# Depthwise convolution: from one full-array matmul per tap and channel group to four 32x32 tiles on the diagonal, with bands laid out by the host

## The chip, the cores and the metric

The kernel runs on one core of one Trainium2 chip. The metric is device time in microseconds, from one launch to the end. Before the change the median of three runs was 1256.08 us (1255.40 to 1256.44).

## What is computed

Four blocks run one after the other on x of shape (4, 32, 32, 128). Only the beginning of the first one matters here: the input is normalised per group of four channels (in the kernel, with the statistics over 4096 elements), goes through a 7x7 depthwise convolution with SAME padding, a ReLU and a batch norm, and then into an attention.

```
y = lax.conv_general_dilated(x, kern, window_strides=(1, 1), padding='SAME',
                             dimension_numbers=('NHWC', 'HWIO', 'NHWC'), feature_group_count=c)
y = jax.nn.relu(y)
y = (y - bn_mean) * (bn_gamma / jnp.sqrt(bn_var + BN_EPS)) + bn_beta
q = jnp.einsum('bhwc,cd->bhwd', y, wq) ...        # attention, a 3x3 convolution, linear attention,
                                                  # two expert layers and a second attention follow
```

## The kernel before, in words

The whole kernel is written by hand: every block has one program per engine, and semaphores order them. `depthwise_conv` is the first block. Its data lie with a partition for (channel quarter r, image column w): partition 32 r + w, four quarters of 32 partitions. On the free axis are the batch, the channel within the quarter and the image row h.

- SyncE loads x in two halves (line 195), then the taps, then small weights and `resid` (line 207).
- The convolution along w is done as a matmul with a banded 32x32 matrix, the one along h by shifting the moving operand. One full 128x128 matmul does four channels at once, one of each quarter: its weights are block diagonal, with four banded 32x32 blocks and zeros between. The tile `conv_taps` [128, 32, 128, 7] keeps these weights with the tap index d innermost, so the 128 weights of one matmul, `taps[:, c, :, d]`, lie 7 floats (28 bytes) apart.
- The zeros of `conv_taps` are written by GpSimd (lines 220 to 222, parts 0 and 2) and ScalarE (lines 281 to 284, parts 1 and 3), 7168 floats per partition and part. After each part is zeroed, SyncE writes the four bands into it (line 203, 16 transfers of 224 KB).
- VectorE takes the statistics (lines 250 and 253), TensorE averages them over partitions (lines 295 and 297), VectorE normalises into `conv_xn` (line 269, 32 instructions in the order in which the channels are needed).
- TensorE then runs 32 channels x 7 taps = 224 source matmuls (line 304), each with 128 moving columns (4 images x 32 rows). In fp32 each is executed as two passes, so the profile counts 448 MATMUL and 448 LDWEIGHTS. They accumulate over the seven taps into PSUM: bank c // 4, columns c % 4 * 128.
- The end of this block is a barrier: in the next one, `attention0`, VectorE transposes the eight banks (line 469), applies ReLU and batch norm (lines 473 and 475), and TensorE projects (line 384).

Three later places are used for comparison. Line 424 is a full 128x128 fp32 matmul with contiguous weights. Line 1193 is one with 72 moving columns. Line 1902, in the second attention, writes the output of head h to partitions 32 h to 32 h + 31, so four consecutive fp32 matmuls use four column tiles of the array (128 rows by 32 columns each) and write different partitions of one PSUM bank:

```
for kb in piece(qi, i):
    for h in range(HEADS):
        n = qi * HEADS + h
        rows = slice(32 * h, 32 * h + 32)
        mm = t.matmul(OUT[qi % 2][rows], val[:, kb, rows], turnedT(n)[:, place(n, kb)],
                      start=(kb == 0), stop=(kb == qi))
```

Line 1598 turns expert gates with matmuls that have only 8 weight columns.

Of the kernel before, what the change touches and what calls it, by code (L numbers as in the profile page):

```python
# [21 lines left out]
P = 128  # L22
# [133 lines left out]
def depthwise_conv(k, y, ctx):  # L156
# [7 lines left out]
    PARTS, EACH = 4, 8  # L164
    xc = k.sb("conv_x", [P, B, 32, H], ctx=ctx)
    xn = k.sb("conv_xn", [P, B, 32, PADDED], ctx=ctx)
    taps = k.sb("conv_taps", [P, 32, P, TAPS], ctx=ctx)
    zero = k.sb("conv_zero", [P, 1], ctx=ctx)
# [9 lines left out]
    taps_zeroed = [sem(f"a_taps_zeroed{i}") for i in range(PARTS)]  # L178
# [11 lines left out]
    with nc.Block() as block:  # L190
        @block.sync
        def _(sp):
            for i in range(2):
                some = slice(i * B // 2, i * B // 2 + B // 2)
                sp.dma_start(xc[:, some], a["x_conv"][:, some]).then_inc(x_loaded[i], 16)
            length = a["taps"].shape[1]
            for i in range(PARTS):
                sp.wait_ge(taps_zeroed[i], 1)
                for r in range(4):
                    windows = bass.AP(a["taps"].tensor, (32 * r + EACH * i) * length,  # L200
                                      [[TAPS, 32], [length, EACH], [1, W * TAPS]])
                    band = taps[32 * r:32 * r + 32, EACH * i:EACH * i + EACH, 32 * r:32 * r + 32]
                    sp.dma_start(band.rearrange("p c w d -> p c (w d)"), windows).then_inc(taps_loaded[i], 16)
            sp.dma_start(bn[:], a["bn"]).then_inc(bn_loaded, 16)
            for dst, src in k.attn_pairs:
                sp.dma_start(dst, src).then_inc(k.attn_loaded, 16)
            sp.dma_start(k.resid[:], a["x_tok"]).then_inc(k.resid_loaded, 16)

        @block.gpsimd
        def _(pool):  # L210
            g = nc.gpsimd
            g.memset(k.group_mean[:], 0.0).then_inc(zeroed, 1)
            g.memset(zero[:], 0.0).then_inc(zeroed, 1)
            g.memset(xn[:, :, :, 0:3], 0.0).then_inc(zeroed, 1)
            g.memset(xn[:, :, :, 3 + H:PADDED], 0.0).then_inc(zeroed, 1)
            pool.wait_ge(zeroed, 4)
            for r in range(4):
                g.memset(k.group_mean[32 * r:32 * r + 32, 32 * r:32 * r + 32], 1.0 / 4096).then_inc(zeroed, 1)
            pool.wait_ge(zeroed, 8)
            for i in (0, 2):  # L220
                part = taps[:, EACH * i:EACH * i + EACH].rearrange("p c w d -> p (c w d)")
                g.memset(part, 0.0).then_inc(taps_zeroed[i], 1)

# [21 lines left out]
        def _(dve):  # L245
# [19 lines left out]
            dve.wait_ge(zeroed, 4)  # L265
# [12 lines left out]
        @block.scalar  # L278
        def _(act):
            s = nc.scalar  # L280
            act.wait_ge(zeroed, 4)
            for i in (1, 3):
                part = taps[:, EACH * i:EACH * i + EACH].rearrange("p c w d -> p (c w d)")
                s.copy(part, zero[:].to_broadcast([P, EACH * P * TAPS])).then_inc(taps_zeroed[i], 1)
            act.wait_ge(averaged, 2)
            s.activation(root[:], ps[:, 1, 0:32], ACT.Sqrt, bias=EPS, scale=float(EACH_PART)).then_inc(rooted, 1)
            act.wait_ge(bn_loaded, 16)
            s.activation(bn_s[:, 0:1], bn[:, 3:4], ACT.Sqrt, bias=EPS).then_inc(rooted, 1)

        @block.tensor  # L290
        def _(pe):
            t = nc.tensor
            pe.wait_ge(zeroed, 8)
# [1772 lines left out]
def layout(np, x, L0_conv_dw_kernel, L0_conv_bn_gamma, L0_conv_bn_beta, L0_conv_bn_mean, L0_conv_bn_var, L0_conv_wq,  # L2066
# [5 lines left out]
    taps = np.zeros((C, 2 * W, TAPS), f)  # L2072
    taps[:, W - 4:W + 3] = np.transpose(L0_conv_dw_kernel[:, ::-1, :, 0], (2, 1, 0))
# [7 lines left out]
    for r in (0, 2):  # L2081
# [9 lines left out]
        "x_conv": np.transpose(x.reshape(B, H, W, 4, 32)[:, :, ::-1], (3, 2, 0, 4, 1)).reshape(P, B, 32, H),  # L2091
        "x_tok": np.transpose(x.reshape(B, H, M, 4, C), (3, 1, 2, 0, 4)).reshape(P, M, B, C),
        "taps": taps.reshape(C, 2 * W * TAPS),
# [28 lines left out]
```

## Time and profile before

| | before |
|---|---|
| median of three runs | 1256.08 us (1255.40 to 1256.44) |
| span of the profiled execution | 1250.6 us |
| TensorE matmul busy | 1037.1 us, 83% |
| TensorE weight load busy | 839.5 us, 67% |
| VectorE busy | 800.4 us, 64% |
| line 304, matmuls | 448 passes, 103.7 us busy, mean 395 ns |
| line 304, weight loads | 448, 103.5 us busy, mean 326 ns |
| mean granted TensorE clock | 0.902 of full speed |

The profile shows one execution. Its span runs from the first to the last instruction; the measured times lie 5.5 us above it. Matmuls are pipelined, so their mean duration is longer than the distance from one to the next: 448 passes of 395 ns fill 103.7 us, one every 231 ns. "PE" is the matmul side of TensorE, "PEld" its weight load, "SPq" the queue of SyncE that issues transfers. The granted clock is 1.00 at 2.4 GHz and 0.50 at 1.2 GHz.

### The profile page before, as it was taken

How to read it: one execution, taken by the hardware profiler on the slowest of the kernel's cores; microseconds unless marked ns; L12 is line 12 of the kernel's file. 1: busy time of each engine (PE TensorE's matmuls, PEld its weight loads, DVE VectorE, ACT ScalarE, POOL GpSimd, SP SyncE). 2: the span in 40 equal slices, each digit the busy share in tenths (PEclk: the TensorE clock that was granted, in tenths of full speed). 3: DMA queues.
4: the chain of work that ended last, by engine and by line, in shares of the span. 5: the costliest groups of instructions: out<-in, count | busy, mean ns of one | idle time of the engine just before them, and what ended most of it. 6: DMA issues, size and time to landing. Idle time of an engine off the chain costs nothing. (4 is left out here: it accounts for less than half of the span.)

```text
span 1250.6 us, 21287 instructions
## 1 busy us (share of the span) xinstructions
PE 1037.1 (83%) x6617; PEld 839.5 (67%) x6618; DVE 800.4 (64%) x1968; ACT 645.5 (52%) x1468; POOL 276.9 (22%) x291
## 2 busy tenths in 40 slices
PE   4999599999554638999998069999999965999998
PEld 4998388778443538888787056766666643787785
DVE  5000856666866667444443578787878865798997
ACT  4000234434343320544454378686877764888886
POOL 5000760000331016777776321000000000000000
PEclk9999799999785765999999569999999977999999
DMA  9000330000000020111112510000000003744740
GB/s 252 9 1 15 129 117 3 0 0 1 0 1 1 1 67 3 50 51 52 50 50 47 136 70 2 2 0 0 0 0 0 0 1 73 131 87 101 114 87 18
DMA packets 35901, 53.86 MB, mean 43 GB/s; under 512 B 4322, under 2 KB 22130, under 8 KB 35208
## 3 DMA queue, kind: packets, MB, share of 16 engines
q1 hardware_dynamic: 31240, 43.75, 15.0%
q0 software_dynamic: 4608, 9.45, 2.7%
q8 instruction: 27, 0.44, 0.1%
q14 instruction: 26, 0.21, 0.1%
HBM read 44.14 MB, written 9.04 MB: 43 GB/s over the span
## 5 line engine op out<-in xcount | busy, mean ns | idle before, releaser
L1947 DVE TENSOR_REDUCE f_neg_max<-psum 128x1 f32<-128x128 f32 (+7 forms) x128 | 95.6, 752 | 16.5 <-PE psum L1875 15.3
L304 PE MATMUL psum<-conv_xn,conv_taps 128*128 128x128 f32 x448 | 103.7, 395 | 1.9 <-DVE conv_xn L269 1.9
L304 PEld LDWEIGHTS psum<-conv_xn,conv_taps 128*128 128x128 f32 x448 | 103.5, 326 | 2.0 <-DVE conv_xn L269 2.0
L938 PE MATMUL psum<-ident,y 128*128 128x128 f32 x128 | 33.0, 408 | 85.1 <-ACT y L898 84.3
L1649 ACT ACTIVATE e_hid<-psum,f_b 128x512 f32<-128x512 f32 x128 | 87.7, 691 | 30.4 <-PE psum L88 28.6
L2003 ACT ACTIVATE f_prob<-psum,f_neg_max 128x128 f32<-128x128 f32 (+7 forms) x128 | 95.2, 745 | 12.9 <-DVE f_neg_max L1947 11.1
L1889 PE MATMUL psum<-ident,f_prob 128*128 128x128 f32 x576 | 89.9, 284 | 12.0 <-ACT f_prob L2003 9.8
L1717 DVE TENSOR_TENSOR e_weighted<-e_hid,e_gate_all 128x512 f32<-128x512 f32 x128 | 87.5, 684 | 11.1 <-DMA e_gate_all<-gate_rows 11.1
L1449 DVE TENSOR_TENSOR e_hid<-e_gate,psum 128x342 f32<-128x342 f32 x72 | 36.8, 511 | 80.3 <-ACT e_gate L1403 78.7
L938 PEld LDWEIGHTS psum<-ident,y 128*128 128x128 f32 x128 | 21.7, 205 | 96.8 <-ACT y L898 96.3
L1310 POOL DMA_INDIRECT y_rows<-e_y_out,e_scatter_to x72 | 71.2, 989 | 28.6 <-issue 19.8
L1408 ACT COPY e_hidT<-psum 128x128 f32<-128x128 f32 (+1 forms) x216 | 42.7, 270 | 67.2 <-PE psum L1351 67.1
L1306 POOL DMA_INDIRECT e_x_in<-x_rows,e_gather_from x72 | 70.0, 972 | 26.7 <-issue 21.6
L1889 PEld LDWEIGHTS psum<-ident,f_prob 128*128 128x128 f32 x576 | 62.8, 143 | 18.7 <-issue 10.5
L570 ACT ACTIVATE b_prob<-psum,b_neg_max 128x1024 f32<-128x1024 f32 x32 | 35.7, 1115 | 70.9 <-DVE b_neg_max L509 70.9
L1873 PE MATMUL psum<-f_k,f_q 128*128 128x512 f32 (+2 forms) x192 | 68.9, 419 | 0.0
L1359 PE MATMUL psum<-w,e_hidT 128*128 (+1 forms) x432 | 65.8, 288 | 1.8 <-ACT e_hidT L1408 1.5
L558 ACT ACTIVATE b_kT_hi<-psum 128x512 fp32r<-128x512 f32 x8 | 4.8, 598 | 117.7 <-PE psum L384 117.7
L469 DVE STREAM_TRANSPOSE y<-psum 128x1024 f32<-128x1024 f32 x4 | 4.6, 1216 | 94.1 <-PEq L190 94.1
L424 PE MATMUL psum<-b_probT,b_val 128*128 128x128 f32 x512 | 62.5, 275 | 0.2 <-ACT b_attT L583 0.2
L1359 PEld LDWEIGHTS psum<-w,e_hidT 128*128 128x128 f32 (+1 forms) x432 | 53.6, 190 | 12.1 <-issue 9.0
L424 PEld LDWEIGHTS psum<-b_probT,b_val 128*128 128x128 f32 x512 | 59.9, 192 | 1.8 <-issue 1.8
(381 smaller groups left out, 2798.0 us busy)
## 6 DMA issues: line engine op xcount, KB each, us to landing
e_gate_all<-gate_rows SPq DMA_DIRECT2D x16, 1024.0 KB, 12.0
conv_taps<-in_taps SPq DMA_DIRECT2D x16, 224.0 KB, 6.5
b_stage<-in_w SPq DMA_DIRECT2D x4, 684.0 KB, 4.7
conv_x<-in_x_conv SPq DMA_DIRECT2D x2, 1024.0 KB, 6.1
resid<-in_x_tok SPq DMA_DIRECT2D x1, 2048.0 KB, 10.6
x_rows<-y SPq DMA_DIRECT2D x1, 2048.0 KB, 8.7
e_xT_hi<-y_rows SPq DMA_DIRECT2D x4, 512.0 KB, 7.0
e_xT_lo<-y_rows SPq DMA_DIRECT2D x4, 512.0 KB, 7.3
```

The costliest lines, as they stand in the source:

```text
L304: t.matmul(ps[:, c // 4, c % 4 * P:c % 4 * P + P], taps[:, c, :, d], xn[:, :, c, d:d + H], start=(d == 0), stop=(d == TAPS - 1))
L424: mm = t.matmul(OUT, val[:, kb], probT[m % 2][:, kb], start=(kb == 0), stop=(kb == 7))
L938: mm = t.transpose(ps[:, m, b * P:b * P + P], xh[:, m * B + b], k.ident[:])
L1306: g.indirect_dma_start(x_in[i % 4][:], None, x_rows, bass.IndirectOffsetOnAxis(gather_from[:, i:i + 1], 0)).then_inc(gathered[i % 4], 16)
L1310: g.indirect_dma_start(y_rows, bass.IndirectOffsetOnAxis(scatter_to[:, i - LAG:i - LAG + 1], 0), y_out[(i - LAG) % 4][:], None).then_inc(s ...
L1359: mm = t.matmul(Y[j % 2], hidT[0:n, c], k.w2[0:n, c, bass.ds(e, 1)].rearrange("p e c -> p (e c)"), start=(c == 0), stop=(c == len(cs) - 1))
L1649: s.activation(hid[n % HID][:], ps[:, n % 4], ACT.Gelu, bias=k.f1_b[:, n:n + 1]).then_inc(hid_taken, 1)
L1717: v.tensor_tensor(weighted[n % RING][:], hid[n % HID][:], gate_all[parity][:, e], ALU.mult).then_inc(multiplied, 1)
L1873: t.matmul(into, qk[0][h][:, qi * P:qi * P + P], qk[1][h][:, some], start=True, stop=(keys > lo + 512), skip_group_check=True)
L1889: mm = t.transpose(TR[:, place(n, kb)], prob[n % 4][:, kb * P:kb * P + P], k.ident[:])
L1947: v.tensor_reduce(neg_max[:, n:n + 1], sc(n), AX.X, ALU.max, negate=True).then_inc(max_ready, 1)
L2003: s.activation(prob[n % 4][:, 0:(n // HEADS + 1) * P], sc(n), ACT.Exp, bias=neg_max[:, n:n + 1], accum_out=total[:, n:n + 1]).then_inc(pro ...
```

## The change

Each 128x128 block-diagonal matmul is replaced by four matmuls with 32x32 weights, one for each quarter r: rows 32 r to 32 r + 31 of weights and moving data, output partitions 32 r to 32 r + 31 of the same PSUM bank and columns. These are the four tiles on the diagonal of the array. The source matmuls become 32 x 7 x 4 = 896. The weights of a tile are `taps[rows, c, d]`, 32 contiguous floats. The tile shrinks from [128, 32, 128, 7] to [128, 32, 7, 32]. The host writes the bands, zeros included, so GpSimd and ScalarE no longer zero anything of it; SyncE loads the taps in 8 transfers of 3584 bytes per partition (459 KB each), with no wait before them. The x input is no longer mirrored along w. TensorE waits for `normed` and for the taps once every four channels.

```diff
-    PARTS, EACH = 4, 8
+    PARTS, EACH = 8, 4
...
-    taps = k.sb("conv_taps", [P, 32, P, TAPS], ctx=ctx)
-    zero = k.sb("conv_zero", [P, 1], ctx=ctx)
+    taps = k.sb("conv_taps", [P, 32, TAPS, W], ctx=ctx)
...
-            length = a["taps"].shape[1]
             for i in range(PARTS):
-                sp.wait_ge(taps_zeroed[i], 1)
-                for r in range(4):
-                    windows = bass.AP(a["taps"].tensor, (32 * r + EACH * i) * length,
-                                      [[TAPS, 32], [length, EACH], [1, W * TAPS]])
-                    band = taps[32 * r:32 * r + 32, EACH * i:EACH * i + EACH, 32 * r:32 * r + 32]
-                    sp.dma_start(band.rearrange("p c w d -> p c (w d)"), windows).then_inc(taps_loaded[i], 16)
+                some = slice(i * EACH, i * EACH + EACH)
+                sp.dma_start(taps[:, some], a["taps"][:, some]).then_inc(taps_loaded[i], 16)
...
-            for i in (0, 2):
-                part = taps[:, EACH * i:EACH * i + EACH].rearrange("p c w d -> p (c w d)")
-                g.memset(part, 0.0).then_inc(taps_zeroed[i], 1)
...
-            for i in (1, 3):
-                part = taps[:, EACH * i:EACH * i + EACH].rearrange("p c w d -> p (c w d)")
-                s.copy(part, zero[:].to_broadcast([P, EACH * P * TAPS])).then_inc(taps_zeroed[i], 1)
...
             for c in range(32):
-                if c % 4 == 0:
-                    pe.wait_ge(normed, c + 4)
                 if c % EACH == 0:
-                    pe.wait_ge(taps_loaded[c // EACH], 64)
+                    pe.wait_ge(normed, c + B)
+                    pe.wait_ge(taps_loaded[c // EACH], 16)
                 for d in range(TAPS):
-                    t.matmul(ps[:, c // 4, c % 4 * P:c % 4 * P + P], taps[:, c, :, d], xn[:, :, c, d:d + H],
-                                    start=(d == 0), stop=(d == TAPS - 1))
+                    for r in range(4):
+                        rows = slice(32 * r, 32 * r + 32)
+                        t.matmul(ps[rows, c // 4, c % 4 * P:c % 4 * P + P], taps[rows, c, d],
+                                 xn[rows, :, c, d:d + H], start=(d == 0), stop=(d == TAPS - 1))
...
-    taps = np.zeros((C, 2 * W, TAPS), f)
-    taps[:, W - 4:W + 3] = np.transpose(L0_conv_dw_kernel[:, ::-1, :, 0], (2, 1, 0))
+    taps = np.zeros((4, W, 32, TAPS, W), f)
+    kern = np.transpose(L0_conv_dw_kernel[:, :, :, 0], (2, 0, 1)).reshape(4, 32, TAPS, TAPS)
+    for to in range(W):
+        for at in range(max(to - 3, 0), min(to + 4, W)):
+            taps[:, at, :, :, to] = kern[:, :, :, at - to + 3]
```

## Rows read from the trace of the kernel before

**Rows 1.** Windows; columns: stretch, length, busy us (instructions) of each engine, PEclk, DMA.

```profile
core 0: us, PE busy (x) PEld busy (x) DVE busy (x) ACT busy (x) POOL busy (x), PEclk, DMA share, GB/s
18.20:122.10 103.90, 103.71 (x448) 103.52 (x448) 7.53 (x31) 0.20 (x1) 1.11 (x3) 1.00 0.15 40
122.10:131.80 9.70, 0.00 (x0) 0.00 (x0) 9.47 (x7) 0.00 (x0) 5.33 (x3) 0.70 0.43 145
```

**Rows 2.** Timeline, first 137 us; columns: start us, length us, what, [idle before, releaser].

```profile
5.88 3.19 DVE L250 BATCH_NORM_STATS2 conv_parts<-conv_x 128x6 f32<-128x128 f32 x16 [5.88 <-DMA conv_x<-in_x_conv]
...
10.06 3.15 DVE L250 BATCH_NORM_STATS2 conv_parts<-conv_x 128x6 f32<-128x128 f32 x16
...
14.43 0.61 PE L295 MATMUL psum<-conv_mv,group_mean 128*128 128x32 f32 x2 [14.43 <-DVE conv_mv L253]
...
17.06 8.35 DVE L269 TENSOR_SCALAR conv_xn<-conv_x,conv_mean,conv_inv 128x128 f32<-128x128 f32 x32
...
18.28 15.51 PE L304 MATMUL psum<-conv_xn,conv_taps 128*128 128x128 f32 x66 [1.88 <-DVE conv_xn L269]
...
122.29 4.64 DVE L469 STREAM_TRANSPOSE y<-psum 128x1024 f32<-128x1024 f32 x4 [94.06 <-PEq L190]
...
131.87 3.75 PE L384 MATMUL psum<-y,wq 128*128 128x512 f32 x4 [9.87 <-DVE y L475]
```

**Rows 3.** Line 304, stretches 18.2:23.4 and 60:90; duration ns min/median/max, first and last start.

```profile
L304 PEld LDWEIGHTS psum<-conv_xn,conv_taps x23: 308/327/329, 18.3 to 23.3; 128*128 128x128 f32 x23
L304 PE MATMUL psum<-conv_xn,conv_taps x22: 429/437/602, 18.3 to 23.3; 128*128 128x128 f32 x22
...
L304 PE MATMUL psum<-conv_xn,conv_taps x132: 388/392/400, 59.7 to 90.0; 128*128 128x128 f32 x132
L304 PEld LDWEIGHTS psum<-conv_xn,conv_taps x131: 324/327/331, 59.8 to 89.9; 128*128 128x128 f32 x131
```

**Rows 4.** Lines 1193 and 424 (160:161.2), contiguous weights; windows over 1193 and 1902.

```profile
L1193 PEld LDWEIGHTS psum<-e_block_hot,e_lane_hot x128: 286/333/333, 466.9 to 493.9; 128*128 128x128 f32 x128
L1193 PE MATMUL psum<-e_block_hot,e_lane_hot x128: 421/421/487, 466.9 to 494.0; 128*128 128x72 f32 x128
...
L424 PE MATMUL psum<-b_probT,b_val x13: 275/275/275, 159.8 to 161.2; 128*128 128x128 f32 x13
L424 PEld LDWEIGHTS psum<-b_probT,b_val x13: 192/192/192, 159.8 to 161.2; 128*128 128x128 f32 x13
...
467.00:494.00 27.00, 27.00 (x127) 27.00 (x128) 22.78 (x94) 0.00 (x0) 21.37 (x31) 0.50 0.00 1
890.50:893.90 3.40, 3.40 (x23) 2.19 (x22) 2.77 (x8) 2.94 (x11) 0.00 (x0) 0.51 0.00 0
```

**Rows 5.** Line 1902, four column tiles: timeline at 801.62, whole span, 893:893.9 alone.

```profile
801.62 1.94 PE L1902 MATMUL psum<-f_probT,f_val 128*32 128x128 f32 x62
...
L1902 PE MATMUL psum<-f_probT,f_val x1152: 272/273/423, 762.1 to 1000.5; 128*32 128x128 f32 x192
...
L1902 PE MATMUL psum<-f_probT,f_val x8: 421/422/423, 893.2 to 893.4; 128*32 128x128 f32 x8
```

**Rows 6.** Tile conv_x, landings; the page's transfers: KB each, us to landing.

```profile
DMA to landing us min/median/max: 5.1/6.1/7.1
...
b_stage<-in_router SPq DMA_DIRECT2D x1, 64.0 KB, 1.7
```

**Rows 7.** Windows while x is loaded and while the taps are; last column GB/s.

```profile
1.66:5.88 4.22, 0.00 (x0) 0.00 (x0) 0.00 (x0) 4.21 (x2) 3.94 (x6) 1.00 0.95 347
9.20:17.00 7.80, 1.24 (x4) 1.00 (x4) 6.02 (x52) 6.60 (x3) 7.46 (x12) 1.00 1.03 216
```

**Rows 8.** DMA queues, stretch 30:122: packets, MB, share of 16 engines.

```profile
q8 instruction: 3, 0.05, 0.2%
```

**Rows 9.** Line 1598, 8 weight columns: timeline, then windows of all engines.

```profile
1043.05 5.70 PE L1598 MATMUL psum<-ident,e_gates 128*8 128x128 f32 x28 [5.46 <-DVE e_gates L1701]
...
1044.10:1047.40 3.30, 3.30 (x17) 1.48 (x16) 0.00 (x0) 2.30 (x4) 0.00 (x0) 0.50 0.05 12
1047.60:1049.50 1.90, 1.58 (x12) 0.67 (x11) 0.00 (x0) 1.76 (x4) 0.00 (x0) 1.00 0.76 163
```

More of the change, by code:

```diff
@@ L177, in depthwise_conv @@
     x_loaded, bn_loaded = [sem(f"a_x_loaded{i}") for i in range(2)], sem("a_bn_loaded")
-    taps_zeroed = [sem(f"a_taps_zeroed{i}") for i in range(PARTS)]
     taps_loaded = [sem(f"a_taps_loaded{i}") for i in range(PARTS)]
@@ L212, in _ @@
             g.memset(k.group_mean[:], 0.0).then_inc(zeroed, 1)
-            g.memset(zero[:], 0.0).then_inc(zeroed, 1)
             g.memset(xn[:, :, :, 0:3], 0.0).then_inc(zeroed, 1)
             g.memset(xn[:, :, :, 3 + H:PADDED], 0.0).then_inc(zeroed, 1)
-            pool.wait_ge(zeroed, 4)
+            pool.wait_ge(zeroed, 3)
             for r in range(4):
                 g.memset(k.group_mean[32 * r:32 * r + 32, 32 * r:32 * r + 32], 1.0 / 4096).then_inc(zeroed, 1)
-            pool.wait_ge(zeroed, 8)
-            for i in (0, 2):
-                part = taps[:, EACH * i:EACH * i + EACH].rearrange("p c w d -> p (c w d)")
-                g.memset(part, 0.0).then_inc(taps_zeroed[i], 1)
+            pool.wait_ge(zeroed, 7)
             g.memset(k.all_mean[:], 1.0 / P).then_inc(consts, 1)
@@ L264, in _ @@
             dve.wait_ge(inverted, 1)
-            dve.wait_ge(zeroed, 4)
+            dve.wait_ge(zeroed, 3)
             for g in range(8):
@@ L280, in _ @@
             s = nc.scalar
-            act.wait_ge(zeroed, 4)
-            for i in (1, 3):
-                part = taps[:, EACH * i:EACH * i + EACH].rearrange("p c w d -> p (c w d)")
-                s.copy(part, zero[:].to_broadcast([P, EACH * P * TAPS])).then_inc(taps_zeroed[i], 1)
             act.wait_ge(averaged, 2)
@@ L292, in _ @@
             t = nc.tensor
-            pe.wait_ge(zeroed, 8)
+            pe.wait_ge(zeroed, 7)
             pe.wait_ge(agreed, 32)
@@ L2090, in layout @@
     return {
-        "x_conv": np.transpose(x.reshape(B, H, W, 4, 32)[:, :, ::-1], (3, 2, 0, 4, 1)).reshape(P, B, 32, H),
+        "x_conv": np.transpose(x.reshape(B, H, W, 4, 32), (3, 2, 0, 4, 1)).reshape(P, B, 32, H),
         "x_tok": np.transpose(x.reshape(B, H, M, 4, C), (3, 1, 2, 0, 4)).reshape(P, M, B, C),
-        "taps": taps.reshape(C, 2 * W * TAPS),
+        "taps": taps.reshape(P, 32, TAPS, W),
         "bn": np.stack([L0_conv_bn_gamma, L0_conv_bn_beta, L0_conv_bn_mean, L0_conv_bn_var], 1),
```

## Prediction

> **What bounds the kernel now.** I read the windows first, to see where the convolution lies and who works beside it. From 18.2 to 122.1 us TensorE is busy 103.7 of 103.9 us with the 448 passes of line 304, its weight load just as long, and everything else rests: 7.5 us of VectorE at the start, 1.1 us of GpSimd [rows 1]. The timeline gives the order around it: x arrives at 5.88, statistics until 14.4, normalisation from 17.06, first matmul at 18.28, and only after the last one, at 122.29, VectorE's transposes, which wait behind the block's barrier [rows 2]. So whatever TensorE saves in this stretch comes off the end one for one, and nothing else can: the taps and their zeroing are not what the first matmul waits for, the normalisation is.
>
> Then I asked why a pass takes 103.7 / 448 = 231 ns. The rows of line 304 in two stretches show it. Its weight load takes 327 ns early and late alike, while its matmul takes 437 ns in the first 5.1 us and 392 ns later [rows 3]. I read the first stretch as the 1.2 GHz level: line 1193, at a granted 0.50, has weight loads of 333 ns with contiguous weights, line 424 at full clock 192 ns [rows 4], so a contiguous load follows the clock and that of line 304 does not. The distance between passes does not change with the clock either: 22 passes in 5.1 us are 232 ns each, 132 in 30.3 us are 230 ns [rows 3]. Against that, full-array passes with contiguous weights and the same 128 moving columns come every 1.4 us / 12.5 = 112 ns [rows 4]. What line 304 waits for is the read of its weights, 28 bytes apart.
>
> **The change part by part.**
>
> *The passes.* 896 source matmuls in fp32 are 1792 passes with 32 rows and 32 columns, in 448 groups of four, one for each quarter. No row shows tiles on the diagonal. The nearest is line 1902: four column tiles, fp32, 128 moving columns, contiguous 32-float weights, one PSUM bank, the same order in the code. 62 records (16 groups of four, two records are missing) take 1.94 us, of which the last pass's own 0.27 us is a tail; the starts span 1.67 us, over 15 intervals 0.111 us per group, the first interval a little longer [rows 5]. I take 0.110 us per group at full clock. At a granted 0.5 [rows 4] a pass of the same kind lasts 422 ns in place of 273 [rows 5], and line 1193 comes every 27.1 / 127 = 213 ns [rows 4]; I take 0.213 us per group.
>
> *The sum.* The block still starts cold. Let the clock rise after 5.2 us as now: 5.2 / 0.213 = 24 groups. The other 424 take 424 x 0.110 = 46.6 us, the last tail 0.2 us: 52.0 us in place of 103.7, 51.7 less. Note what this says: contiguous weights in the full array would give 448 x 0.112 = 50 us as well. The gain is from the layout; four tiles only carry it without slowing it, since each stands for a quarter of one old pass.
>
> *Waits in the loop.* Four channels are 28 groups, 3.1 us; VectorE gives the four normalised pieces for them in 8.35 / 8 = 1.04 us [rows 2]. It stays ahead, though the margin was 6.5 us per step before. Queued behind such a wait are only matmuls of the same loop.
>
> *The taps.* 3.67 MB as before, but issued from 1.7 us on, right behind x. x moves at 347 GB/s, the old taps in 896-byte pieces at 216 [rows 7]. The two halves of x land 5.1 and 7.1 us after issue [rows 6], at 5.9 and 8.3 us: 2.4 us apart for issues 0.4 us apart, so one SyncE transfer is served ahead of the next. Then 3.67 MB at 216 to 347 GB/s are there by 19 to 25 us and the first eighth by 10.4 us, well before 18.28; the last eighth is needed some 24 us after that. If the taps took a share of x's rate all the same, x's second half has 10.06 - 8.3 = 1.8 us of slack on VectorE [rows 2, 6]; half the rate for 2.4 us costs at most 0.6 us, and up to 3 us if the first half suffers as well. I take 0.
>
> *The zeroing.* It ends before line 304 starts and nothing on the path waits for it, so its removal is worth 0. GpSimd's constants and ScalarE's table load move into the first 10 us; VectorE's statistics run beside GpSimd now as well, so I price that at 0, with 0.5 us either way. The small loads and `resid` sit on SyncE behind the taps. They land no later than now and are first needed in the next block, which starts at about 71 us.
>
> *After the barrier.* Transposes, batch norm and the first projection wait 9.7 us at a falling clock [rows 1]; the clock falls in that gap in either kernel, so the tail moves as a whole. Where the clock's steps fall against it may change: 2 us either way.
>
> Profiled span 1250.6 - 51.7 = 1198.9 us; the median lies 5.5 us above the span, 1256.1 - 51.7 = 1204.4 us.
>
> **The rivals.**
>
> *The clock stays low, 1248 us.* Each tile uses a sixteenth of the array, four together a quarter. If that does not raise the clock, 448 x 0.213 = 95.4 us, 8.3 less than now. For it: line 1193 keeps TensorE busy for 27 us and is granted 0.50 all that time [rows 4]. Against it: line 1598, whose weights have 8 columns, ran at 0.50 from 1043 on, one pass after the other, and the clock rose to 1.00 around 1047.5 with nothing else on TensorE [rows 9]. So 8 weight columns did not keep it down there; weights of few rows are not shown.
>
> *The tiles of the diagonal do not overlap, about 1352 us.* This is the slower side. Four column tiles share all rows; the new tiles share neither rows nor columns but one PSUM bank. If a bank can be written by one row tile at a time, each pass takes the time of one alone: 5.2 us for 24 passes and 1768 x 0.110 = 194.5 us, 199.7 in place of 103.7, 96 us more. It turns at 103.7 / 1792 = 58 ns per pass. The Trainium skill states this rule, in "TensorEngine Tiling (Array Packing)", Restrictions and Gotchas: different row tiles cannot access the same PSUM bank at once. No row here has several row tiles; line 1902 has four tiles in one bank on different partitions without harm [rows 5], as the new ones are, so I give it a small chance.
>
> *Only two passes overlap, about 1254 us.* The two passes of one source matmul use the same tile and follow each other. If the order is strict, the second pass of one tile runs beside the first of the next, and each source matmul costs 0.110 us: 24 passes' worth cold, then about 884 x 0.110 + 5.2 = 102 us, 2 less than now. Line 1902 has the same order and 62 passes in 1.94 us, 27 ns each [rows 5], which such an order cannot reach. The skill's "TensorE: Matmul & The Clock Gate", Part 3, has matmuls strictly in program order in start and end; by it this would be the outcome, and the row speaks for queues that run apart by tile.
>
> *Instructions do not arrive fast enough, up to 1228 us.* 3584 instructions in 52 us are four times as many as before. Three instruction packets served some 800 instructions of TensorE in 92 us [rows 8], about one for 265; the new loop needs 14, one every 3.8 us. The shortest small transfer of the trace lands in 1.7 us [rows 6]. Hidden, as now, it costs nothing; shown in full, 14 x 1.7 = 24 us. Line 1902 has shown this pace only for 1.9 us at a time.
>
> *It does not do what it says, 1256 us.* If the moving operand with its runs of 32 floats, not the weights, sets the 231 ns, a group takes 231 ns still. The weight load that ignores the clock speaks against it [rows 3].
>
> **How the numbers follow.** Forecast 0.62; slow instruction supply 0.12; low clock 0.10; tiles not overlapping 0.07; moving operand 0.05; pairs 0.04. The forecast's own bounds are 1200 (107 ns per group, an earlier rise of the clock, 2 us of luck behind the barrier) and 1210 (x later by 3 us, a later rise of the clock). The range 1200 to 1250 takes in the supply and clock cases as well, and leaves out the last three, 0.16, and a little at the lower edge. About 0.2%, 2.5 us, is what a measurement of this kernel can tell from no change. Faster by more: 0.62 + 0.12 + 0.10 and half of the pairs, with a little off for the edges, 0.85. Same: 0.05 and the other half of the pairs, 0.07. Slower: 0.08.
>
> **What would show it.** Right: 1792 passes of line 304's successor in about 52 us, from about 18.3 to 70.3; weight loads near 110 ns and matmuls near 273 after the first 5 us (422 in them), each wait for `normed` short. Wrong in the clock: 0.50 in the windows from 25 to 70 us. Wrong in the overlap: one pass every 110 ns. Pairs: 55 ns. Supply: gaps of 1 to 2 us, once in 256 instructions or so. x delayed: the first statistics after 6 us, or a gap before the second sixteen.

## The result and the profile after

The changed kernel takes 1204.35 us (median of 4 runs, 1202.93 to 1205.98); the kernel before took 1256.26 us (1255.40 to 1257.06) on the same chip. The ratio is 0.9595, interval 0.9583 to 0.9607: 4.0% faster. The forecast was 1204.4 us.

The page of the kernel after, its first lines and the queue that brings instructions:

```profile
span 1201.2 us, 23965 instructions
PE 986.6 (82%) x7961; PEld 788.0 (66%) x7962; DVE 802.0 (67%) x1968; ACT 631.3 (53%) x1465; POOL 263.8 (22%) x288
...
q8 instruction: 37, 0.61, 0.2%
```

The timeline of the same execution (start us, length us, what, [idle before, releaser]) answers to [rows 2]; the convolution's matmuls are on line 289 now:

```profile
6.00 3.19 DVE L238 BATCH_NORM_STATS2 conv_parts<-conv_x 128x6 f32<-128x128 f32 x16 [6.00 <-DMA conv_x<-in_x_conv]
...
10.17 3.16 DVE L238 BATCH_NORM_STATS2 conv_parts<-conv_x 128x6 f32<-128x128 f32 x16
...
17.18 8.29 DVE L257 TENSOR_SCALAR conv_xn<-conv_x,conv_mean,conv_inv 128x128 f32<-128x128 f32 x32
...
18.35 51.99 PE L289 MATMUL psum<-conv_xn,conv_taps 32*32 32x128 f32 x1792 [1.82 <-DVE conv_xn L257]
...
54.69 6.99 PEld L289 LDWEIGHTS psum<-conv_xn,conv_taps 32*32 32x32 f32 x255 [0.27 <-issue]
61.88 8.19 PEld L289 LDWEIGHTS psum<-conv_xn,conv_taps 32*32 32x32 f32 x297 [0.20 <-issue]
70.64 4.64 DVE L454 STREAM_TRANSPOSE y<-psum 128x1024 f32<-128x1024 f32 x4 [44.90 <-PEq L188]
```

x lands 0.1 us later than before, the first matmul starts 0.07 us later, and 1792 passes then run for 51.99 us with no break on the matmul side, in place of 448 in 103.71 [rows 1]. Everything up to 18.3 us stood still; the transposes behind the barrier start at 70.64 in place of 122.29.

The windows over the block (columns as in [rows 1]; the number in brackets counts passes) and the durations of line 289 (ns, min/median/max, as in [rows 3]):

```profile
18.35:22.50 4.15, 4.15 (x80) 3.75 (x84) 4.15 (x17) 0.07 (x1) 0.00 (x0) 1.00 0.94 395
22.50:54.00 31.50, 31.50 (x1152) 31.46 (x1148) 3.20 (x14) 0.00 (x0) 0.00 (x0) 1.00 0.03 10
54.00:63.00 9.00, 9.00 (x323) 8.52 (x315) 0.00 (x0) 0.00 (x0) 0.00 (x0) 1.00 0.02 5
...
L289 PEld LDWEIGHTS psum<-conv_xn,conv_taps x1792: 101/103/173, 18.3 to 70.0; 32*32 32x32 f32 x200
L289 PE MATMUL psum<-conv_xn,conv_taps x1792: 264/267/417, 18.3 to 70.1; 32*32 32x128 f32 x200
```

Eighty passes, 20 groups, come in the first 4.15 us (0.21 us each); then 1152 passes, 288 groups, in 31.5 us: 0.109 us each. The weight load is 103 ns in place of 327 [rows 3]. The clock column reads 1.00 in the first window too, as it did before; passes of 417 ns there are the 1.2 GHz level, since line 1902 takes 422 at a granted 0.51 [rows 5]. Their durations and distances, not the column, are the witness for the level wherever "slow" passes are counted below. By that measure the clock is up from 22.5 us, a little earlier than before, where the 437 ns passes reach 23.3 [rows 3].

### The profile page after: what moved, and what is told of

It is laid out like the page before. It is cut to its first block and busy times, and to the rows that moved or that the text cites. A ratio compares the mean times of both kernels' runs of the same rounds, so it can differ in the third digit from the quotient of the medians.

```text
span 1201.2 us, 23965 instructions
## 1 busy us (share of the span) xinstructions
PE 986.6 (82%) x7961; PEld 788.0 (66%) x7962; DVE 802.0 (67%) x1968; ACT 631.3 (53%) x1465; POOL 263.8 (22%) x288
## 5 line engine op out<-in xcount | busy, mean ns | idle before, releaser
L1702 DVE TENSOR_TENSOR e_weighted<-e_hid,e_gate_all 128x512 f32<-128x512 f32 x128 | 87.6, 685 | 11.3 <-DMA e_gate_all<-gate_rows 11.3
L923 PEld LDWEIGHTS psum<-ident,y 128*128 128x128 f32 x128 | 21.8, 206 | 96.5 <-ACT y L883 95.8
L1874 PEld LDWEIGHTS psum<-ident,f_prob 128*128 128x128 f32 x576 | 63.2, 144 | 18.3 <-issue 10.5
L1938 DVE COPY f_probT<-psum 128x384 f32<-128x384 f32 (+3 forms) x96 | 54.9, 572 | 8.5 <-PE psum L1874 8.3
L1994 ACT COPY f_probT<-psum 128x384 f32<-128x384 f32 (+3 forms) x96 | 44.1, 459 | 28.8 <-PE psum L1874 27.6
L1384 ACT CAST e_x_hi<-psum 128x128 fp32r<-128x128 f32 x72 | 19.1, 265 | 76.0 <-PE psum L1322 73.7
L494 DVE TENSOR_REDUCE b_neg_max<-psum 128x1 f32<-128x1024 f32 x32 | 39.1, 1222 | 28.9 <-PE psum L88 28.9
```

What stands on the lines that cost most here:

```text
L1702: v.tensor_tensor(weighted[n % RING][:], hid[n % HID][:], gate_all[parity][:, e], ALU.mult).then_inc(multiplied, 1)
L1874: mm = t.transpose(TR[:, place(n, kb)], prob[n % 4][:, kb * P:kb * P + P], k.ident[:])
```

## What was tested

Three questions were left by a total that fits. Is it the contiguous weights or the four tiles that bring the gain? How near is the loop to the rivals, which did not show? And what could be had beyond it? In the table the block is the time from the convolution's first matmul to the end of its last; "slow" counts passes at the 1.2 GHz level. Runs with an interval were compared with the kernel before on the same chip, whose median there lay between 1253.5 and 1256.3 us.

| kernel | us | ratio to before (95%) | block us | slow |
|---|---|---|---|---|
| before, another execution | 1254.21 | | 103.71 | 19 |
| after | 1204.35 | 0.9583 to 0.9607 | 51.99 | 72 |
| full array, contiguous | 1203.22 | 0.9563 to 0.9595 | 53.10 | 26 |
| tiles, weights 28 bytes apart | 1204.87 | one run | 52.14 | 48 |
| tap loop innermost | 1425.13 | one run | 274.97 | all |
| the same, 128 rows | 1298.81 | one run | 147.81 | 22 |
| sixteen tiles | 1204.05 | 0.9571 to 0.9603 | 52.08 | 1181 |
| after, kept warm | 1204.17 | 0.9588 to 0.9620 | 53.18 | 4 |
| full array, kept warm | 1201.34 | 0.9561 to 0.9599 | 50.31 | 0 |
| tiles of 64 | 1183.02 | 0.9419 to 0.9451 | 32.44 | 157 |
| tiles of 64, kept warm | 1181.77 | 0.9409 to 0.9441 | 30.44 | 59 |
| tiles of 64, `resid` later | 1175.38 | 0.9356 to 0.9391 | 28.78 | 56 |
| the same, kept warm | 1176.75 | 0.9368 to 0.9399 | 28.55 | 20 |

### Layout or tiles

The first kernel keeps full-array matmuls, 448 passes, and gives them contiguous weights:

```diff
+            flat_taps = taps[:].rearrange("p c d w -> p (c d w)")
...
+                    pe.wait_ge(taps_loaded[min(c // EACH + 1, PARTS - 1)], 16)
...
-                    for r in range(4):
-                        rows = slice(32 * r, 32 * r + 32)
-                        t.matmul(ps[rows, c // 4, c % 4 * P:c % 4 * P + P], taps[rows, c, d],
-                                 xn[rows, :, c, d:d + H], start=(d == 0), stop=(d == TAPS - 1))
+                    at = min((c * TAPS + d) * W, 32 * TAPS * W - P)
+                    t.matmul(ps[:, c // 4, c % 4 * P:c % 4 * P + P], flat_taps[:, at:at + P],
+                             xn[:, :, c, d:d + H], start=(d == 0), stop=(d == TAPS - 1))
```

> The layout alone: 224 source matmuls (448 passes) of the full 128x128 array as before, but their 128 weights lie side by side. The weights are 128 neighbouring floats of the new tile, so the convolution's values are not the reference's; number, shape and order of everything else are those of the changed kernel. Theory 1 (the 28-byte step of the weights cost the time, tiles add nothing): about 4.2 us at the lower clock with 213 ns a pass, then 428 passes at 110 to 112 ns, 52 us in all, time within 3 us of the changed kernel, near 1204. Rival (four tiles working at once are what is faster, or the moving operand with its runs of 32 floats set the old pace): passes still every 231 ns, 103.7 us in all, near 1256.

The second keeps the four tiles and puts the taps back into the old order, `d` innermost, so that the 32 weights of a row stand 28 bytes apart:

```diff
-    taps = k.sb("conv_taps", [P, 32, TAPS, W], ctx=ctx)
+    taps = k.sb("conv_taps", [P, 32, W, TAPS], ctx=ctx)
...
-                        t.matmul(ps[rows, c // 4, c % 4 * P:c % 4 * P + P], taps[rows, c, d],
+                        t.matmul(ps[rows, c // 4, c % 4 * P:c % 4 * P + P], taps[rows, c, :, d],
```

> The tiles alone: four 32x32 tiles as in the changed kernel, but the 32 weights of each are again 28 bytes apart. The old full load of 128 such weights took 231 ns, 1.8 ns each, so 32 of them take 58 ns. If the four tiles' loads follow one another, a group of four passes takes 4 x 58 = 231 ns and the time is that of before, about 1256. If each tile's weights are read beside the others', 58 ns hides behind the 110 ns of the moving columns and the time stays near 1204: then tiles would also have cured the step, by another way than the layout. I expect the second, at 0.6, because in the changed kernel the four loads of a group are issued within some 10 ns of each other and each lasts 103 ns all the same.

Durations of the convolution's line, the full array first, the strided tiles second (ns, min/median/max):

```profile
L290 PEld LDWEIGHTS psum<-conv_xn,conv_taps x448: 187/189/334, 18.3 to 71.0; 128*128 128x128 f32 x150
L290 PE MATMUL psum<-conv_xn,conv_taps x448: 271/273/583, 18.3 to 71.1; 128*128 128x128 f32 x150
```

```profile
L289 PEld LDWEIGHTS psum<-conv_xn,conv_taps x1792: 128/130/168, 18.4 to 70.1; 32*32 32x32 f32 x200
L289 PE MATMUL psum<-conv_xn,conv_taps x1792: 264/267/422, 18.4 to 70.2; 32*32 32x128 f32 x200
```

Either half alone is enough. Contiguous weights bring the full array from 231 to 112 ns per pass: 1203.22 us, as good as the change. Tiles with the old spacing come just as fast, 1204.87 us: a load of 32 columns takes 130 ns spaced (58 were expected) and 103 contiguous. Four loads of 130 ns fall into every 110 ns, so they run side by side, and even the spaced ones do not slow the groups. What was slow before was spaced weights 128 wide, and each half of the change takes one of the two away.

### Where the rivals would have been real

One kernel swaps the two inner loops, so that the fourteen passes of a tile follow each other:

```diff
-                for d in range(TAPS):
-                    for r in range(4):
+                for r in range(4):
+                    for d in range(TAPS):
```

> The changed kernel with the two inner loops swapped: all seven taps (14 passes) of one tile, then the next tile. Same instructions, other order. If a pass only has to wait for its own tile and those behind it can pass by, the tiles still overlap and the block takes 52 us (time near 1204). If passes start in the order of the program, 14 passes of one tile must go one by one and only the borders between tiles overlap: 448 + 1344 x about (13/14) in all, 1792 x 110 ns x 13/14 = 183 us plus the cold start, block about 185 us, time near 1338. I expect the second at 0.7: the changed kernel's passes of one source matmul follow each other in the program and still overlap with those of the other tiles, which asks for a few places to wait in, not for 14.

Windows and durations of that kernel, far into the block:

```profile
60.00:165.00 105.00, 105.00 (x690) 85.35 (x688) 0.00 (x0) 0.00 (x0) 0.00 (x0) 1.00 0.00 1
...
L289 PE MATMUL psum<-conv_xn,conv_taps x1792: 416/416/417, 18.3 to 292.9; 32*32 32x128 f32 x200
```

It takes 1425.13 us, 169 more than before and 87 more than the slower outcome that was expected. Two of the prediction's rivals are at work in it. The order: the 1792 passes have only 1284 distinct starts, 214 ns apart. That is 10 for each tile's 14 passes, where the expectation had 13: about four passes overlap with the next tile's, the others wait for the tile that they share. So tiles run beside each other only as far as the source order brings them within a few passes of one another. And the clock: every pass takes 416 ns, from the first to the last of 275 us, with TensorE busy throughout. The clock column says 1.00 here too, but duration and distance are those of line 1193 and of line 1902 at a granted 0.50 or 0.51 [rows 4, 5]: by them the clock never rose, which the expectation had not reckoned with.

The next kernel has the same order, with all 128 rows in each tile's weights and moving data:

```diff
-                        t.matmul(ps[rows, c // 4, c % 4 * P:c % 4 * P + P], taps[rows, c, d],
-                                 xn[rows, :, c, d:d + H], start=(d == 0), stop=(d == TAPS - 1))
+                        t.matmul(ps[rows, c // 4, c % 4 * P:c % 4 * P + P], taps[:, c, d],
+                                 xn[:, :, c, d:d + H], start=(d == 0), stop=(d == TAPS - 1))
```

> e3_taps_inner with 128 rows in every tile in place of 32: weights of 128 rows and 32 columns, moving data of 128 rows, still one column tile for seven taps, then the next (the sums then run over all four quarters, so the convolution's values are not the reference's). In e3_taps_inner TensorE worked without a pause for 275 us with matmuls of 416 ns, a pass every 213 ns, and never got the full clock; line 1598 of the kernel before got it with 128 rows and 8 columns. Theory (the number of rows in use is what kept it down): the clock rises within the first 5 us, a pass every 107 ns, block about 5 + 272 / 2 = 140 us, time near 1291. Rival (one tile at a time keeps the clock down, whatever its rows): block 275 us, time near 1425. I expect the theory at 0.75.

```profile
L289 PE MATMUL psum<-conv_xn,conv_taps x1792: 270/272/422, 18.2 to 165.7; 128*32 128x128 f32 x200
```

With 128 rows, 22 passes are slow and the last of them starts at 21.8 us. The block is 147.81 us, 8 more than expected. Line 1598 had already shown the clock rise on narrow weights [rows 9]; what differs between these two runs, each executed once, is the rows. In these runs passes of mostly one 32-row tile at a time stay at 1.2 GHz, and four such tiles at once do not. The changed kernel has the low-clock rival two swapped lines away.

### How near the instruction supply is

Sixteen tiles, each of the four row quarters into four column quarters with four channels at once, would run four times as fast as four if a group of sixteen took the 110 ns of a group of four:

```diff
-            for c in range(32):
+            for i in range(PARTS):
...
+                    for j in range(4):
+                        for r in range(4):
+                            rows, into, c = slice(32 * r, 32 * r + 32), slice(32 * j, 32 * j + 32), 4 * i + j
+                            t.matmul(ps[into, r + 4 * (i % 2), i // 2 * P:i // 2 * P + P], taps[rows, c, d],
+                                     xn[rows, :, c, d:d + H], start=(d == 0), stop=(d == TAPS - 1))
```

> All sixteen tiles of the array: row tile r as now, and four channels at once in the four column tiles, each output in a PSUM bank of its own per row tile; the order in which channels come out is made up for by the host in bn, wq, wk and wv. Still 1792 passes. If sixteen overlap as four do, the passes need 112 x 110 ns = 12.3 us and something else sets the end: VectorE's normalisation ends at 25.5 us, and the instructions, of which the changed kernel fetched 14 packets of about 1.1 us each, one in 3.6 us. Theory (all overlap, the packets follow one another without a pause): 14 x 1.1 to 2.2 = 15 to 31 us, block 20 to 33 us, time 1172 to 1186. Rival A (only tiles that share neither rows nor columns overlap, so four at a time): block 52 us, time near 1204. Rival B (four streams of moving data into one row tile compete): block 52 us or longer. I expect the theory at 0.6.

The timeline of the sixteen tiles, TensorE only:

```profile
18.21 4.71 PE L289 MATMUL psum<-conv_xn,conv_taps 32*32 32x128 f32 x218 [1.82 <-DVE conv_xn L257]
...
24.95 2.87 PE L289 MATMUL psum<-conv_xn,conv_taps 32*32 32x128 f32 x127 [2.04 <-issue]
28.52 2.81 PE L289 MATMUL psum<-conv_xn,conv_taps 32*32 32x128 f32 x128 [0.69 <-issue]
...
31.98 2.81 PE L289 MATMUL psum<-conv_xn,conv_taps 32*32 32x128 f32 x128 [0.66 <-issue]
...
35.45 2.88 PE L289 MATMUL psum<-conv_xn,conv_taps 32*32 32x128 f32 x127 [0.66 <-issue]
...
54.48 1.90 PE L289 MATMUL psum<-conv_xn,conv_taps 32*32 32x128 f32 x128 [0.69 <-issue]
57.94 1.90 PE L289 MATMUL psum<-conv_xn,conv_taps 32*32 32x128 f32 x128 [1.55 <-issue]
```

The block takes 52.08 us, as with four tiles. That is the number of rival A, but not its reason, for the sixteen do overlap: at full clock the 128 passes of a burst start within 1.64 us, 13 ns each, where four tiles give one every 27.6 ns. That is twice as fast and not four times; why not more stays open. What ends the gain is the time between bursts. They start 3.46 to 4.35 us apart, 3.70 in the mean of twelve intervals, with nothing to wait for between them but "issue", and q8 moves 13 packets in the block. 128 passes are 256 instructions with their weight loads, one packet. The shortest distance is 3.46 us at either clock: the first bursts run at the 1.2 GHz level and take 2.81 us, those from 54 us on run at 2.4 GHz, take 1.90, and the pause grows by as much. A packet's own transfer takes 0.9 to 1.4 us of this, and its burst begins 2.3 to 3.0 us after the transfer does, so most of the interval is not the moving of bytes. The changed kernel consumes 128 passes in 32 x 0.1104 = 3.53 us. The host puts the rows of batch norm and projection weights into the order of the outputs, as in the later kernels.

So the changed kernel stands on two limits at once: TensorE's 110 ns per group, and a supply that gives 256 instructions every 3.5 to 3.7 us or so. It has no steady margin over the second. It also has a store: the sixteen tiles ran 218 passes before their first pause, so that much lay ready when the block began, and the cold start uses it slowly. The two weight-load gaps of 0.27 and 0.20 us in its timeline are where it touches the limit.

If so, the cold start can't be had back in it. The next kernel fills TensorE's idle time before the block with 46 full-array matmuls whose results nobody reads, in three lots:

```diff
+            def keep_warm(n):
+                for i in range(n):
+                    t.matmul(ps[:, 7, 0:P], k.group_mean[:], k.group_mean[:], start=True, stop=True)
+            keep_warm(36)
             pe.wait_ge(agreed, 32)
...
+            keep_warm(3)
             pe.wait_ge(chain, 4)
             t.matmul(ps[:, 1, 0:32], k.group_mean[:], spread[:], start=True, stop=True).then_inc(averaged, 1)
+            keep_warm(7)
```

> The changed kernel, with 46 full-array matmuls of a constant tile into a PSUM bank that is written again later, placed in TensorE's idle time before the first convolution matmul (36 before the statistics, 3 and 7 after its two small matmuls). They should leave the clock at 2.4 GHz when the convolution starts. The changed kernel spends 4.2 us in 20 groups of 213 ns; at 110 ns they take 2.2 us, 2.0 us less. Theory 1 (only the clock and the moving columns set the pace): block 50.0 us, time near 1202.3. Theory 2 (the sixteen-tile kernel showed the second limit: 256 instructions of TensorE need about 3.6 us to be fetched, so 3584 need 50 us less what is fetched ahead; the changed kernel sits at both limits at once): the faster start is given back in gaps of 1 us and more, block 51 to 52 us, time near 1204. I expect theory 2 at 0.65.

The same lines in the full-array kernel, which needs a quarter of the instructions:

> The same 46 matmuls ahead of the full-array kernel with contiguous weights (whose convolution values are not the reference's, as in e1_full_contiguous). It has 896 instructions where the changed kernel has 3584, so no fetch limits it. Block in e1 53.1 us with 25 passes at 213 ns; those at 112 ns take 2.5 us less: block 50.5 us, time near 1200.7, under either theory. If the block stays at 53 us, the added matmuls did not raise the clock and e5_warm says nothing.

Timelines, the four tiles kept warm first, the full array kept warm second:

```profile
18.76 3.84 PE L295 MATMUL psum<-conv_xn,conv_taps 32*32 32x128 f32 x126
23.10 7.26 PE L295 MATMUL psum<-conv_xn,conv_taps 32*32 32x128 f32 x256 [0.49 <-issue]
...
30.56 10.90 PE L295 MATMUL psum<-conv_xn,conv_taps 32*32 32x128 f32 x383 [0.20 <-issue]
...
41.70 3.73 PE L295 MATMUL psum<-conv_xn,conv_taps 32*32 32x128 f32 x128 [0.23 <-issue]
```

```profile
17.97 42.27 PE L296 MATMUL psum<-conv_xn,conv_taps 128*128 128x128 f32 x376 [0.18 <-DVE conv_xn L257]
```

The warm start works on both: 4 slow passes in place of 72, none in place of 26. The full array turns it into 2.8 us of block (53.10 to 50.31). Against the kernel before, each on its own chip, even this does not show: 0.9561 to 0.9599 with the warm start, 0.9563 to 0.9595 without. The tiles lose it again, 51.99 to 53.18: the block starts 0.4 us later and then pauses for 0.2 to 0.5 us at a time, 1.5 us in all, where 51 to 52 was expected. The idle matmuls are instructions too, and the block uses its store faster; which of the two costs how much was not separated.

### Fewer instructions

With tiles of 64 rows and 64 columns, two row halves by two column halves, a group of four passes does two channels at once, in half the instructions. The host writes each band into a 64-wide block with zeros beside it, which doubles the taps to 7.3 MB.

```diff
-    taps = k.sb("conv_taps", [P, 32, TAPS, W], ctx=ctx)
+    taps = k.sb("conv_taps", [P, 32, TAPS, 2 * W], ctx=ctx)
...
+                for d in range(TAPS):
+                    for j in range(2):
+                        for r in range(2):
+                            rows, into, c = slice(64 * r, 64 * r + 64), slice(64 * j, 64 * j + 64), 2 * i + j
+                            t.matmul(ps[into, r + 2 * (i % 4), i // 4 * P:i // 4 * P + P], taps[rows, c, d],
+                                     xn[rows, :, c, d:d + H], start=(d == 0), stop=(d == TAPS - 1))
```

> Four 64x64 tiles: two row tiles with two channel quarters each (block diagonal, half of the 64x64 weights zero, laid out by the host) times two column tiles for two channels at once; the order in which channels come out is made up for in bn, wq, wk and wv. 448 source matmuls, 896 passes, 1792 instructions, in 224 groups of four. The two column tiles of a row tile read different moving columns of the same rows. If the four overlap as on the diagonal: 20 groups at 213 ns and 204 at 110 ns are 26.8 us, and 7 packets of instructions at 3.6 us are 25.2 us: block 27 to 28 us, time near 1204.3 - 24.5 = 1180. If tiles that share rows do not overlap: two at a time, block 49 to 52 us, near 1203. The taps are 7.3 MB in place of 3.7; at the 350 to 440 GB/s of the changed kernel's load they are there by 29 us at the latest, each part ahead of its use. I expect the first at 0.8, since sixteen tiles overlapped within each burst.

And the same with the idle matmuls from above:

> e7_tiles64 with the 46 matmuls of e5_warm ahead. Theory 1: 2.0 us less than e7_tiles64, block 25 us. Theory 2 (fetching of instructions): 1792 instructions are 7 packets, 25.2 us less what is there at the start; VectorE's normalisation ends 7.2 us into the block and is no limit. Block 25 to 27 us, time 1178 to 1180.

Timeline and windows of the first of them:

```profile
18.27 12.77 PE L290 MATMUL psum<-conv_xn,conv_taps 64*64 64x128 f32 x344 [1.83 <-DVE conv_xn L257]
...
33.58 17.13 PE L290 MATMUL psum<-conv_xn,conv_taps 64*64 64x128 f32 x552 [2.53 <-issue]
```

```profile
28.00:31.00 3.00, 3.00 (x111) 2.80 (x104) 0.00 (x0) 0.00 (x0) 0.00 (x0) 1.00 0.92 393
31.00:33.60 2.60, 0.07 (x6) 0.02 (x3) 0.00 (x0) 0.00 (x0) 0.00 (x0) 1.00 0.29 113
33.60:37.00 3.40, 3.40 (x72) 3.40 (x75) 0.00 (x0) 0.00 (x0) 0.00 (x0) 0.56 0.02 5
```

1183.02 and 1181.77 us. Against the kernel before, each on its own chip, that is a ratio of 0.9435 and 0.9425 where the change has 0.9595, some 20 us better, though the blocks of 32.4 and 30.4 us are 3 to 5 longer than expected. The intervals of the two overlap: the 2.0 us that the warm start takes off the block do not show in the whole. TensorE stops for 2.5 us at a packet, right behind a stretch in which the DMA engines were 92% busy with `resid`, and the clock is at 0.56 in the 3.4 us after it, with 72 passes. Did the packet queue behind that transfer? The last two kernels hold `resid` back until the last channels' first tap:

```diff
+            sp.wait_ge(far, 1)
             sp.dma_start(k.resid[:], a["x_tok"]).then_inc(k.resid_loaded, 16)
...
-                            t.matmul(ps[into, r + 2 * (i % 4), i // 4 * P:i // 4 * P + P], taps[rows, c, d],
-                                     xn[rows, :, c, d:d + H], start=(d == 0), stop=(d == TAPS - 1))
+                            mm = t.matmul(ps[into, r + 2 * (i % 4), i // 4 * P:i // 4 * P + P], taps[rows, c, d],
+                                          xn[rows, :, c, d:d + H], start=(d == 0), stop=(d == TAPS - 1))
+                            if (i, d, j, r) == (15, 0, 1, 1):
+                                mm.then_inc(far, 1)
```

> The 64x64 tiles of e7, with one thing moved: the 2 MB load of `resid` waits for the first tap of the last channels and so starts some 1.7 us before the end of the block, where before it ran at about 400 GB/s from some 26 to 33 us. The late packet: in e7 the one gap of 2.53 us, from 31.0 to 33.6 us, stands where instructions are due (at 256 for each 3.5 us TensorE has no spare) while the 16 DMA engines are busy with `resid` at a share of 0.92. If the packet was late because it queued there, the gap shrinks to 0.5 us or less, the clock does not fall after it (72 slow passes there cost about 1.9 us), and the block goes from 32.4 to 28 to 29 us: 1179 us. Rival, the gap belongs to a place in the program, or comes from the packets' own pace: it stays at 2 to 2.5 us and the kernel at 1183 us. `resid` itself lands some 6 us after the block, ahead of the wait for it, and costs nothing.

> e8 (64x64 tiles, clock kept up by idle matmuls) with `resid` loaded at the end of the block, as in e11. In e8 the gap of 2.43 us stood at 25.5 to 27.9 us, with the last taps and the small loads still on the DMA engines (3.5 us of `resid` at most). The late packet: if `resid` was what it queued behind, the gap is 0.5 us or less and the block 27 us: 1178 us. If the taps were, the gap stays at 1.5 to 2.5 us and the block at 29 to 30.5: 1180 to 1182 us. Rival, a place in the program: 2.4 us, 30.4 us, 1182 us.

The timeline of the first:

```profile
18.27 7.86 PE L292 MATMUL psum<-conv_xn,conv_taps 64*64 64x128 f32 x217 [1.82 <-DVE conv_xn L259]
...
27.65 19.40 PE L292 MATMUL psum<-conv_xn,conv_taps 64*64 64x128 f32 x679 [1.52 <-issue]
```

The gap at 31 us is gone, and so is the slow stretch behind it: the block is 28.78 us, as expected. So that gap did not belong to a place in the program. But one of 1.52 us is left at 26.1 us, in the warm kernel one of 1.47, where 0.5 was the most I allowed. They begin as the taps' own transfers end (the DMA engines' share is 0.83 in the 2.1 us ahead of the gap). By its numbers, 1.47 us and a block of 28.55, the warm kernel came out near what was expected if the taps are what the packet queues behind. The queues of the warm kernel say the same, first in 20.3 to 25.3 us, where no packet of instructions moves, then in 25.3 to 26.4 us (packets, MB, share of 16 engines):

```profile
q1 hardware_dynamic: 688, 2.02, 100.0%
...
q8 instruction: 1, 0.02, 5.7%
```

The long stop in each of the four kernels with tiles of 64 ends 2.4 to 2.5 us after a packet starts, and that packet starts just as the engines come free of data: at 25.2 to 25.4 us behind the taps in three of them, at 31.2 us behind `resid` in the first. That the packet waits for the data ahead of it is shown for `resid`, by moving it; for the taps only the times speak, as moving them wasn't tried. The warm start brings nothing on top here (the intervals of the last two kernels overlap).

More than half of the 9.35 us between the two profiled executions without the warm start (1184.18 and 1174.83; the medians lie 7.6 apart) was not expected at all. The block gives 3.66. Another 4.70 lie between the barrier's transposes and the first projection, 10.97 us before and 6.27 now, and they tell what the tail behind the barrier is made of; the last 1.0 us is not traced. The timelines there, the kernel after first, the last kernel but one second:

```profile
75.20 1.78 DVE L458 TENSOR_SCALAR y<-y,bn 128x1024 f32<-128x1024 f32 x1
76.52 3.48 POOL L153 TENSOR_TENSOR conv_w_lo<-b_stage,conv_w_hi 128x1368 fp32r<-128x1368 f32 x1
77.02 4.79 DVE L460 TENSOR_SCALAR y<-y,bn_s,bn 128x1024 f32<-128x1024 f32 x1
79.87 1.39 POOL L151 CAST conv_w_hi<-b_stage 128x1368 fp32r<-128x1368 f32 x1
...
81.96 3.75 PE L369 MATMUL psum<-y,wq 128*128 128x512 f32 x4 [11.62 <-DVE y L460]
```

```profile
51.91 0.71 DVE L463 TENSOR_SCALAR y<-y,bn 128x1024 f32<-128x1024 f32 x1
52.66 0.81 DVE L465 TENSOR_SCALAR y<-y,bn_s,bn 128x1024 f32<-128x1024 f32 x1
...
53.62 3.75 PE L374 MATMUL psum<-y,wq 128*128 128x512 f32 x4 [6.57 <-DVE y L465]
...
56.91 3.47 POOL L153 TENSOR_TENSOR conv_w_lo<-b_stage,conv_w_hi 128x1368 fp32r<-128x1368 f32 x1
57.29 3.64 DVE L463 TENSOR_SCALAR y<-y,bn 128x1024 f32<-128x1024 f32 x1
```

The batch norm's two steps on 128x1024 floats take 0.71 and 0.81 us while GpSimd rests and up to 4.79 us beside its splitting of the next weights. `resid`, issued late, now lies ahead of those weights on SyncE's queue (they land 8.1 to 9.3 us after issue in place of 4.1 to 5.4), so GpSimd's work starts 3.5 us behind the first step and not beside it. The Trainium skill, "SBUF — State Buffer", Who interferes with whom, has VectorE's two-port modes and GpSimd share one pair of ports, held for a whole instruction by whichever came first; the rows agree: the step that starts 0.50 us behind GpSimd's 3.48 us one lasts through it, and through the 1.39 us after it.

## Why the prediction was right, and where it was not

**What bounds the kernel: right.** 51.7 us were to come off the block, 51.72 did, and the barrier's transposes start 51.65 earlier. The weight load's 327 ns were the bound: with contiguous weights and the full array kept, the same 448 passes take 53.10 us.

**"The gain is from the layout; four tiles only carry it": half right.** Contiguous weights in the full array do give the same time. But with spaced weights the tiles give it too (52.14 us), which the sentence excludes. It took 231 ns as the price of spacing, where it was the price of spacing across 128 columns.

**The sum of the block: right, with two small errors that cancel.** It had 24 groups in 5.2 us, then 424 at 0.110. There were 20 in 4.2 us and 428 at 0.1104, and two pauses that together cost 0.3 us. 52.0 forecast, 51.99 measured: the last digit is luck. Weight loads of 103 ns for 110 and matmuls of 267 for 273 make no difference.

**x, taps, zeroing, waits in the loop: right in what they cost, with two slips.** First statistics at 6.00 for 5.88 us, first matmul at 18.35 for 18.28, no wait for `normed` or the taps after the first. The taps landed 9.5 us after issue (median), and at the latest 12.3 after an issue by 5.7: by 18 us, ahead of the forecast 19 to 25, since the load ran at about 400 GB/s and not at 216 to 347. The other slip is a factor of two. Four channels are 28 source matmuls for each quarter, but 56 groups of passes in fp32: 6.2 us in the new loop and not 3.1, 12.9 in the old one and not 6.5, and the last eighth of the taps is needed some 45 us after the first matmul and not 24. It made the margins look half as wide as they are, and changed nothing in the sum, which has 448 groups.

**From the span to the median, and the tail: wrong, and lucky.** The sum ran to a span of 1198.9 us and added 5.5 because "the median lies 5.5 us above the span". The span was 1201.2. In every run here an execution lies 1.7 to 1.9 us above its own span; the rest of the 5.5 was that the profiled execution of before was some 3.7 us shorter than the median. A good part of that is the tail: 9.57 us from the transposes to the first projection in that execution, 11.21 in the other one of before, 11.32 after. The prediction had the tail "move as a whole" and gave the clock's steps for its 2 us either way. The 2 us covered the 1.75 between those tails, but the mechanism was another: it is the batch norm beside GpSimd, with each step between 0.71 and 4.8 us long, by how it falls against GpSimd's work. From median to median the sum is 1256.1 - 51.7 and needs no span, and there the kernel lost 51.9 us. That it hits 1204.35 to within 0.1 us is chance: the four executions spread over 3 us.

**The rivals.** *Low clock*: fell here; with four quarters at once the passes are at 2.4 GHz from 22.5 us on. With mostly one at a time they stay at 1.2 GHz for 275 us. *Tiles not overlapping*: fell. The Trainium skill, "TensorEngine Tiling (Array Packing)", Restrictions and Gotchas, does not let different row tiles use one PSUM bank at once; here four row tiles, on different partitions of one bank, all start within every 110 ns, and for them these runs do not bear it out. *Pairs*: fell. Both passes of a source matmul do follow each other on one tile, and the groups still come every 110 ns, so the tiles' queues run apart; the loop with the taps innermost shows how far, some four passes. *The moving operand sets the pace*: fell, since the moving data kept its runs of 32 floats. *Instruction supply*: no cost to speak of, but not for the reason given. It asked whether 1.7 us of transfer is hidden or shown, packet by packet. The sixteen tiles show a pace instead: 256 instructions every 3.46 us at best and 3.70 in the mean, against a need of 256 in 3.53. There is no steady margin in that; what lay ready at the start carried the block, which the argument could not see.

## What to carry over

Read a weight load's time against both its width and its spacing, and if it ignores the clock, change either. Before splitting matmuls into smaller tiles, divide the time of the loop by its instructions: below some 14 ns for each on TensorE the supply decided here, and larger tiles with zeros in them beat smaller ones (1183 us against 1204). And look at what a moved transfer lets start earlier or later on other engines: half of `resid`'s gain in the profiled executions was VectorE no longer beside GpSimd.

## What the runs showed of the hardware that I had not expected

- TensorE is given 256 instructions, weight loads included, every 3.46 to 4.35 us when it can take more; a pause of 2.5 us at a packet, behind a stretch with the DMA engines 92% busy, went when that transfer was moved.
- Sixteen 32x32 tiles at full clock start a pass every 13 ns within a burst, four tiles one every 27.6.
- Passes of mostly one 32-row tile at a time left TensorE at 1.2 GHz for 275 us though it was never idle (416 ns each); with 128 rows in the same order the level was 2.4 GHz after 3.6 us (272 ns).
- Weights 28 bytes apart cost 327 ns at 128 columns and 130 at 32, against 189 and 103 contiguous.
- VectorE's pass over 128x1024 floats takes 0.7 to 0.8 us alone and up to 4.8 us beside GpSimd; the way from the barrier to the first projection is 9.6 to 11.3 us with that, 6.3 without.
